# A graph attention layer on one core: TensorE's warm-up moved, small VectorE work spread over ScalarE and GpSimd, the last three steps split into halves of four row tiles

## The chip, the cores and the metric

The kernel runs on one core of a Trainium2 chip. The metric is the device time of one execution in microseconds (us). Engines are called TensorE (PE in the profile, its weight loads PEld), VectorE (DVE), ScalarE (ACT), GpSimd (POOL) and SyncE (SP, which issues most DMAs).

## The reference

`x` is 8192 x 128, `adj` a symmetric 0/1 matrix of 8192 x 8192 with some 17 neighbours in a row, `W` 128 x 128, and there are 4 heads of 32 features.

```python
h0 = maximum(layernorm(x), 0)
h = (h0 @ W).reshape(n, 4, 32)
src = einsum('nhd,d->nh', h, a[:32, 0]); dst = einsum('nhd,d->nh', h, a[32:, 0])
e = src[:, :, None] + dst.T[None]          # n x heads x n
e = where(e > 0, e, 0.2 * e); e = where(adj > 0, e, -9e15)
out = einsum('nhm,mhd->nhd', softmax(e), h).reshape(n, 128)
return x + layernorm(out) * gamma + beta
```

## The kernel before

**The idea.** Where `src + dst` is positive, exp(e) is a product of a row factor and a column factor; where it is negative it is another such product, with the slope 0.2. So the kernel needs only masks of zeros and ones (in fp8), and multiplies them on TensorE with prepared column weights. It works in `BLOCKS` = 8 blocks of 1024 output rows (`IB` = 8 row tiles of 128, one PSUM bank each) and, in each block, `NT` = 64 steps, one for each tile of 128 columns: `STEPS` = 512.

**The head (once).** Eight loads of x (8 tiles each). For each: `stats_of` (VectorE, L587 and L591), `rstd_of` (GpSimd, L521 to L527), eight Relu activations into `hn` (ScalarE, L895), eight transpositions on TensorE (`turn_rows`, L999), a copy by VectorE to `hnT` (L625), and sixteen fp32 matmuls against `Wsb` and the small `WA` (L1012, L1013; each is two passes in the profile). ScalarE copies the result from PSUM to `haug` and `sd` (L902, L904) and only then (`h_copied`) may TensorE write the next group there. TensorE's order is its program's: `turn_rows(st+1)` comes ahead of the matmuls of group `st`. Before this loop it transposes W (L981), makes `WARM[0]` = 5 idle matmuls of the identity (L985), waits for the copy of W's transpose, makes `WA` (L990), waits for its copy (`wa_copied`) and makes `WARM[1]` = 12 more idle matmuls, whose results nobody reads.

**From the head to the first block.** TensorE transposes `sd` broadcast along the columns into eight half banks (L1021, numbered q = 0 to 7), which ScalarE copies to `s_first` (L912), and then into `psturn` (L1026), which VectorE copies (L664) for a store to DRAM. VectorE reduces maxima (L638 to L640), GpSimd takes the maximum over the partitions (L544), VectorE derives `negd` and `steep` from `sd` (L641, L642) and the biases, ScalarE makes eight Exp activations (L916, L917) and `coefs` (L920). Then the column weights are made in groups of `WG` = 4 tiles: `scale` (VectorE, L742), `high` (ScalarE, L933), `low` (VectorE, L749); two groups ahead of the first step, the other fourteen in steps 0 to 55 of block 0. GpSimd sums the tiles of `haug` over the eight groups (L535, `sum_tiles`); the last of these sums is made behind L544. TensorE multiplies the eight tile sums with ones (L1033, `hsum_made`), VectorE copies the result (L868) and splits it into three bf16 parts (`mean_parts`, L841 to L848); TensorE needs them at step 6, and VectorE waits for them ahead of `masks(2)`.

**A step t.** VectorE and ScalarE compare `s_rows` with the column's value for the four heads, one instruction of 1024 elements for each head: `signs(t)` at L769 (VectorE, the heads of `dve_signs(t)`) and L949 (ScalarE, the other heads, into the same buffer, `DEEP` = 4 steps deep). `masks(t)` (VectorE, L783) ands them with the edges that a DMA has transposed, into one of `NMASK` = 3 buffers. In every second step VectorE also turns 1 MB of `adj` into bytes (`edges`, L613). `products(t)` on TensorE makes, for each of the 8 row tiles, one matmul of 264 columns (L1089), three of 132 (L1092) and two of 66 (L1095, L1097). VectorE's order in a step is `scale` if due, `signs(t+1)`, `edges`, `masks(t)`, `low` if due.

```python
            return [0] if t % 2 == 0 or t % 8 == 7 else [0, 1]   # dve_signs(t)
```

**The end of a block.** `copy_sums` (ScalarE, L962) copies row tile by row tile from PSUM, each as soon as `tile_done` says so (the last with `masks_used`). `finish_rows(b, q, stage)` (VectorE, L808 to L832, GpSimd's power at L570 and L572) normalizes four row tiles (q = 0 or 1) in stages 0 to 9. Behind the last block all stages stand in a row: stages 0 to 6 of q = 0, the same of q = 1, then stages 8 and 9 of each, and a store.

Of the kernel before, what the change touches and what calls it, by code (L numbers as in the profile page):

```python
# [9 lines left out]
def bass_gat_preln_kernel(nc, x, adj, W, a, gamma, beta, out):  # L10
# [27 lines left out]
    P = 128  # L38
# [43 lines left out]
    MEAN_K = 6  # L82
    WARM = 5, 12
    FIRST_G = 2
# [4 lines left out]
    with ctx:  # L89
# [257 lines left out]
        def dve_signs(t):  # L347

            return [0] if t % 2 == 0 or t % 8 == 7 else [0, 1]

# [141 lines left out]
        def _(pool):  # L492
# [52 lines left out]

            sum_tiles(PSTEPS - 1)
            pool.wait_ge(consts_loaded, 32)
# [15 lines left out]
            takes = fast(pool)  # L563
            with pool.If(takes > 0):

                for b in range(BLOCKS):
                    for q in range(2):
                        buf = rows_last if b == BLOCKS - 1 and q == 1 else rows_buf
                        pool.wait_ge(rows_step[q], b * 9 + 7)
                        nc.gpsimd.tensor_tensor(buf["var"], buf["mv"][:, :, 1], epsc[:, 0:HB], ALU.add).then_inc(var_made, 1)  # L570
                        pool.wait_ge(var_made, b * 2 + q + 1)
                        nc.gpsimd.tensor_tensor(buf["rstd"], buf["var"], mhalf[:, 0:HB], ALU.pow).then_inc(rows_step[q], 1)  # L572
# [7 lines left out]
        def _(dve):  # L580
# [59 lines left out]
            nc.vector.tensor_reduce(small[:, 2 * H:2 * H + 1], hmax, axis=AX.X, op=ALU.max).then_inc(col_max, 1)  # L640
            nc.vector.tensor_scalar(negd[:, :, :].rearrange("p t h -> p h t"), sd[:, H:2 * H, :], -1.0, None, ALU.mult)  # L641
            nc.vector.tensor_scalar(steep[:, :, :].rearrange("p t h -> p h t"), sd[:, H:2 * H, :], -STEEP, None, ALU.mult).then_inc(steep_made, 1)  # L642

# [18 lines left out]
            edges(AHEAD_U - 2)  # L662
            dve.wait_ge(s_turned, 1)
            nc.vector.tensor_copy(sd_st, psturn[:, 0:4 * P].rearrange("p (k n) -> p k n", n=P)).then_inc(s_copied, 1)  # L664
            edges(AHEAD_U - 1)
# [65 lines left out]
            with dve.If(takes > 0):  # L731
# [25 lines left out]

                dve.wait_ge(coefs_made, 1)


# [75 lines left out]

                def mean_parts():

                    dve.wait_ge(hsum_copied, 1)
                    step = chain_on(dve, dve_step)  # L840
                    nc.vector.tensor_copy(mean_rows[0:32].rearrange("p h c -> p (h c)"), hsum[0:32])  # L841
                    step(nc.vector.tensor_copy(part16, hsum[:, :]))
                    step(nc.vector.tensor_tensor(split[:, 0], hsum[:, :], part16, ALU.subtract))
                    nc.vector.tensor_copy(mean_rows[32:64].rearrange("p h c -> p (h c)"), split[32:64, 0])
                    step(nc.vector.tensor_copy(part16, split[:, 0]))
                    step(nc.vector.tensor_tensor(split[:, 1], split[:, 0], part16, ALU.subtract))
                    dve.sem_clear(dve_step)
                    nc.vector.tensor_copy(mean_rows[64:96].rearrange("p h c -> p (h c)"), split[64:96, 1]).then_inc(mean_made, 1)  # L848

                signs(0)  # L850
                for t in range(STEPS):
# [14 lines left out]
                    masks(t)  # L866
                    if t == 0:
                        nc.vector.tensor_copy(hsum[:, :], phsum).then_inc(hsum_copied, 1)  # L868
                    if t == 1:
                        mean_parts()  # L870
                    if g < WSTEPS and t % WG == WG - 1:
# [15 lines left out]
        def _(act):  # L887
# [20 lines left out]
            for h in range(H):  # L908
                for half in range(2):
                    q = 2 * h + half  # L910
                    act.wait_ge(first_turned, q + 1)
                    nc.scalar.activation(s_first[:, h, half * 4 * P:(half + 1) * 4 * P], pfirst[q][:, :], ACT.Copy).then_inc(first_copied, 1)  # L912

            act.wait_ge(bias_made, 1)
            for h in range(H):
# [3 lines left out]
            act.wait_ge(y_made, 1)  # L919
            nc.scalar.activation(coefs[:, :, :].rearrange("p t h -> p h t"), yv, ACT.Exp, scale=SLOPE - 1.0).then_inc(coefs_made, 1)  # L920
            def general():
                with act.Fori(0, NT * H) as m:

                    act.wait_ge(gen_logits, m + 1)
                    nc.scalar.activation(probs, logits, ACT.Exp, bias=neg_max, accum_out=denom).then_inc(gen_probs, 1)
# [52 lines left out]
        def _(pe):  # L978
# [3 lines left out]
            def warm(n):  # L982

                for _ in range(n):
                    nc.tensor.matmul(pwarm[:, 0:P], ident[:, :], ident[:, :], start=True, stop=True)  # L985

            warm(WARM[0])
            pe.wait_ge(wt_copied, 1)
            pe.wait_ge(a_loaded, 16 * 2 * H)
            nc.tensor.matmul(pmisc[:, F:F + 2 * H], WT, Asd, start=True, stop=True).then_inc(wa_made, 1)  # L990
            pe.wait_ge(wa_copied, 1)

# [8 lines left out]

            warm(WARM[1])
            turn_rows(0)
            for st in range(PSTEPS):
                if st + 1 < PSTEPS:
                    turn_rows(st + 1)

                pe.wait_ge(hnT_copied, st + 1)
                if st >= 1:
                    pe.wait_ge(h_copied, st)  # L1010
                for t in range(PG):
                    nc.tensor.matmul(ph[t // 4][:, (t % 4) * F:(t % 4 + 1) * F], hnT[:, st % 2, t], Wsb, start=True, stop=True)  # L1012
                    last = nc.tensor.matmul(psd[:, t * 2 * H:(t + 1) * 2 * H], hnT[:, st % 2, t], WA, start=True, stop=True)  # L1013
                last.then_inc(h_made, 1)
            for h in range(H):
                for half in range(2):
                    q = 2 * h + half
                    if q == 4:
                        pe.wait_ge(h_copied, PSTEPS)
                    for t in range(4):  # L1020
                        last = nc.tensor.transpose(pfirst[q][:, t * P:(t + 1) * P],  # L1021
                                                   sd[:, h, 4 * half + t:4 * half + t + 1].broadcast_to([P, P]), ident[:, :])
                    last.then_inc(first_turned, 1)
            pe.wait_ge(first_copied, 1)
# [5 lines left out]
            pe.wait_ge(first_copied, 3)  # L1030
            pe.wait_ge(tiles_summed, PSTEPS - 1)
            for t in range(PG):
                last = nc.tensor.matmul(phsum, ones[:, :], tile_sums[:, t].rearrange("p h c -> p (h c)"),  # L1033
                                        start=t == 0, stop=t == PG - 1)
            last.then_inc(hsum_made, 1)
# [30 lines left out]
            with pe.If(takes > 0):  # L1066
                pe.wait_ge(tiny_made, 4)

                def products(t):

# [5 lines left out]
                    pe.wait_ge(masks_made, t + 1)  # L1076
                    for it in range(IB):
                        cols = slice(it * P, (it + 1) * P)
# [20 lines left out]
                        if k == NT - 1 and it < IB - 1:  # L1099
                            last.then_inc(tile_done, 1)  # L1100
                    last.then_inc(masks_used, 1)

                for t in range(STEPS):
                    products(t)
            with pe.Else():
# [22 lines left out]
```

## Time and profile before

| | us |
|---|---|
| median of 3 runs | 1621.05 |
| lowest and highest of them | 1616.3, 1621.11 |
| the profiled execution | 1624.13 |
| its span, first to last instruction | 1622.2 |
| mean granted TensorE clock (1 is full speed) | 0.987 |

Times in rows are us from the span's start. In the profile, a row of the timeline is one instruction or a run of alike ones (xN), with start and length, the engine, the line, what is written from what, and in brackets the idle time ahead of it with what ended it. A matmul's length contains its way through the array, so that neighbours overlap: for the pace one takes the distance of starts.

### The profile page before, as it was taken

What the parts mean: (1) busy time and instruction counts of PE and PEld (TensorE: products, weight loads), DVE (VectorE), ACT (ScalarE), POOL (GpSimd) and SP (SyncE); (2) the same over time, 40 slices, a digit from 0 to 9 for tenths busy, and PEclk for the clock granted to TensorE, in tenths of its full rate; (3) what the DMA queues carried; (4) which work ended last, traced back from release to release, by engine and by line L of the source; (5) the groups of instructions that cost most, each with busy time, mean ns of one, the idle gap of its engine ahead of it and who ended that gap; (6) DMA issues with size and microseconds to landing.
All of it is one profiled execution on the core that took longest, in us unless ns stands there. A gap on an engine that the chain in (4) does not pass through costs nothing. (4 is left out here: it accounts for less than half of the span.)

```text
span 1622.2 us, 55469 instructions
## 1 busy us (share of the span) xinstructions
PE 1538.5 (95%) x25049; PEld 1461.0 (90%) x25049; DVE 1538.4 (95%) x2064; ACT 1500.4 (92%) x1548; POOL 125.1 (8%) x88
## 2 busy tenths in 40 slices
PE   7788889999999999999999999999999999999995
PEld 6688889999999999999999998999989999999995
DVE  6799999999989999999999998999989999999996
ACT  6699999999999999999999998999989999999993
POOL 6300000011000110010100110000100101001200
PEclk9799999999999999999999999999999999999998
DMA  6668899999998999988999899889998999999860
GB/s 187 169 160 225 193 238 225 230 232 249 262 247 226 234 233 265 260 222 225 257 264 223 227 251 273 219 225 253 230 265 235 238 228 258 268 232 227 218 159 15
DMA packets 370671, 366.89 MB, mean 226 GB/s; under 512 B 275840, under 2 KB 301312, under 8 KB 370432
## 3 DMA queue, kind: packets, MB, share of 16 engines
q1 hardware_dynamic: 369392, 362.80, 88.9%
q8 instruction: 197, 3.23, 0.8%
q10 hardware_dynamic: 1040, 0.52, 0.1%
q14 instruction: 42, 0.34, 0.1%
HBM read 291.70 MB, written 4.46 MB: 183 GB/s over the span
## 5 line engine op out<-in xcount | busy, mean ns | idle before, releaser
L1092 PE MATMUL psum<-weights,maskB 128*128 128x132 f16 x12288 | 1405.7, 223 | 0.0
L1089 PE MATMUL psum<-weights,edge_cols 128*128 128x264 f16 x4096 | 1142.2, 279 | 45.3 <-DVE maskB L783 43.9
L1092 PEld LDWEIGHTS psum<-weights,maskB 128*128 128x128 fp8e4 x12288 | 1053.3, 98 | 66.9
L1097 PE MATMUL psum<-weights,maskB 128*128 128x66 f16 x4096 | 803.9, 196 | 0.0
L1095 PE MATMUL psum<-weights,maskB 128*128 128x66 f16 x4096 | 796.7, 195 | 0.0
L949 ACT ACTIVATE below<-hbig,steep 128x1024 fp8e4<-128x1024 f32 x672 | 704.5, 1142 | 33.0 <-DVE maskB L783 31.8
L949 ACT ACTIVATE below<-s_first,steep 128x1024 fp8e4<-128x1024 f32 x672 | 705.4, 1140 | 27.5 <-DVE maskB L783 26.0
L783 DVE TENSOR_TENSOR maskB<-below,edge_cols 128x2048 uint16<-128x2048 uint16 x512 | 625.8, 1222 | 48.7 <-issue 23.5
L1089 PEld LDWEIGHTS psum<-weights,edge_cols 128*128 128x128 fp8e4 x4096 | 401.8, 98 | 53.3 <-DVE maskB L783 25.8
L1097 PEld LDWEIGHTS psum<-weights,maskB 128*128 128x128 fp8e4 x4096 | 400.7, 98 | 0.0
L1095 PEld LDWEIGHTS psum<-weights,maskB 128*128 128x128 fp8e4 x4096 | 395.0, 96 | 0.0
L613 DVE TENSOR_SCALAR region<-region 128x2048 uint8<-128x2048 f32 x256 | 316.6, 1237 | 0.0
L769 DVE TENSOR_SCALAR below<-hbig,negd 128x1024 uint8<-128x1024 f32 x352 | 255.5, 750 | 0.0
L769 DVE TENSOR_SCALAR below<-s_first,negd 128x1024 uint8<-128x1024 f32 x352 | 254.6, 747 | 0.0
L570 POOL TENSOR_TENSOR hbig<-hbig,epsc 128x4 f32<-128x4 f32 x15 | 32.7, 2179 | 1449.7 <-DVE hbig L824 1449.7
L572 POOL TENSOR_TENSOR hbig<-hbig,mhalf 128x4 f32<-128x4 f32 x15 | 53.2, 3545 | 1.2
L962 ACT ACTIVATE hbig<-psum 128x495 f32<-128x495 f32 x64 | 30.8, 584 | 11.7 <-PE psum L1097 11.7
L1012 PE MATMUL psum<-below 128*128 128x128 f32 x128 | 31.3, 338 | 4.6 <-ACT sd L904 4.1
L895 ACT ACTIVATE weights<-weights,below 128x128 f32<-128x128 f32 x64 | 25.4, 488 | 8.4 <-POOL below L527 8.4
L1012 PEld LDWEIGHTS psum<-below 128*128 128x128 f32 x128 | 21.3, 209 | 6.2 <-issue 5.4
L902 ACT ACTIVATE hbig<-psum 128x512 f32<-128x512 f32 x16 | 8.7, 595 | 18.4 <-PE psum L1013 18.4
L808 DVE TENSOR_TENSOR hbig<-hbig 128x924 f32<-128x924 f32 x16 | 17.9, 1118 | 7.0 <-ACT hbig L962 7.0
(103 smaller groups left out, 385.0 us busy)
## 6 DMA issues: line engine op xcount, KB each, us to landing
region<-in_adj_dram SPq DMA_DIRECT2D x256, 1024.0 KB, 7.8
hbig<-sd_scratch SPq DMA_DIRECT2D x16, 512.0 KB, 6.5
s_first<-sd_scratch SPq DMA_DIRECT2D x12, 512.0 KB, 6.4
edge_cols<-region SPq DMA_TRANSPOSE x256, 7.6
x_res<-in_x_dram SPq DMA_DIRECT2D x8, 512.0 KB, 6.8
out_dram<-x_res SPq DMA_DIRECT2D x16, 256.0 KB, 6.5
weights<-in_x_dram SPq DMA_DIRECT2D x7, 512.0 KB, 7.1
weights<-in_x_dram ACTq DMA_DIRECT2D x1, 512.0 KB, 4.2
```

The costliest lines, as they stand in the source:

```text
L570: nc.gpsimd.tensor_tensor(buf["var"], buf["mv"][:, :, 1], epsc[:, 0:HB], ALU.add).then_inc(var_made, 1)
L572: nc.gpsimd.tensor_tensor(buf["rstd"], buf["var"], mhalf[:, 0:HB], ALU.pow).then_inc(rows_step[q], 1)
L613: nc.vector.tensor_scalar(rows8[:, u % NROW], adj_in[:, u % NADJ], 0.0, MINUS, ALU.is_gt, ALU.mult).then_inc(edges_made, 1)
L769: last = nc.vector.tensor_scalar(below8[:, t % DEEP, h], s_rows[b % 2][:, h], negd[:, k:k + 1, h], PLUS, ALU.is_lt, ALU.mult)
L783: nc.vector.tensor_tensor(maskB16[:, t % NMASK], below16[:, t % DEEP], cols16[:, group % 2, j].unsqueeze(1).broadcast_to([P, H, BI // 2]), ...
L949: last = nc.scalar.activation(below[:, t % DEEP, h], s_rows[b % 2][:, h], ACT.Sigmoid, bias=steep[:, k:k + 1, h], scale=-STEEP, saturate=F ...
L962: nc.scalar.activation(sums[:, it], acc_f[it], ACT.Copy).then_inc(acc_copied, 1)
L1012: nc.tensor.matmul(ph[t // 4][:, (t % 4) * F:(t % 4 + 1) * F], hnT[:, st % 2, t], Wsb, start=True, stop=True)
L1089: nc.tensor.matmul(acc_u[it][:, ::2], edge_cols[:, group % 2, j, cols], weights_all[:, k, ::2], start=k == 0, stop=False, skip_group_check ...
L1092: nc.tensor.matmul(acc[it][:, h::H], maskB[:, t % NMASK, h, cols], w[:, h::H], start=False, stop=False, skip_group_check=True)
L1095: nc.tensor.matmul(acc[it][:, 2 * H - 1::H], mB, w[:, 2 * H - 1:3 * H:H], start=False, stop=False, skip_group_check=True)
L1097: last = nc.tensor.matmul(acc[it][:, H - 1:2 * H:H], mB, w[:, H - 1::3 * H], start=False, stop=False, skip_group_check=True)
```

## The change

- TensorE: 18 idle matmuls directly behind W's transposition, none behind `WA`. The wait for `wa_copied` moves behind `turn_rows(1)`, ahead of the first group's matmuls. The transpositions for q = 0 and 1 (L1021) move ahead of the last group's matmuls.
- The sum over the tiles: the last group's tiles go to TensorE directly (8 more matmuls into `phsum`), and GpSimd's last `sum_tiles` goes.
- `negd`, `steep`, the copy of `psturn` and the copy of `phsum` go from VectorE to ScalarE, the last two behind `coefs` and, for `phsum`, behind a wait for `hsum_made`; `mean_parts` goes to GpSimd.
- `dve_signs`: in steps 5, 21, 37 and 53 ScalarE makes one comparison more and VectorE one less.
- The last `TAIL` = 3 steps: row tiles 0 to 3 of all three steps first, then row tiles 4 to 7 of all three.

```diff
-    WARM = 5, 12
+    TAIL = 3
+    WARM = 18
...
-            return [0] if t % 2 == 0 or t % 8 == 7 else [0, 1]
+            return [0] if t % 2 == 0 or t % 8 == 7 or t < NT and t % 16 == 5 else [0, 1]
...
-            sum_tiles(PSTEPS - 1)
...
             with pool.If(takes > 0):
+                pool.wait_ge(hsum_copied, 1)
+                step = chain()
+                step(nc.gpsimd.tensor_copy(mean_rows[0:32].rearrange("p h c -> p (h c)"), hsum[0:32]))
+                step(nc.gpsimd.tensor_copy(part16, hsum[:, :]))
+                step(nc.gpsimd.tensor_tensor(split[:, 0], hsum[:, :], part16, ALU.subtract))
...
-            nc.vector.tensor_scalar(negd[:, :, :].rearrange("p t h -> p h t"), sd[:, H:2 * H, :], -1.0, None, ALU.mult)
-            nc.vector.tensor_scalar(steep[:, :, :].rearrange("p t h -> p h t"), sd[:, H:2 * H, :], -STEEP, None, ALU.mult).then_inc(steep_made, 1)
...
-            dve.wait_ge(s_turned, 1)
-            nc.vector.tensor_copy(sd_st, psturn[:, 0:4 * P].rearrange("p (k n) -> p k n", n=P)).then_inc(s_copied, 1)
...
-                    if t == 0:
-                        nc.vector.tensor_copy(hsum[:, :], phsum).then_inc(hsum_copied, 1)
-                    if t == 1:
-                        mean_parts()
...
+            nc.scalar.activation(negd[:, :, :].rearrange("p t h -> p h t"), sd[:, H:2 * H, :], ACT.Copy, scale=-1.0)
+            nc.scalar.activation(steep[:, :, :].rearrange("p t h -> p h t"), sd[:, H:2 * H, :], ACT.Copy, scale=-STEEP).then_inc(steep_made, 1)
             act.wait_ge(bias_made, 1)
...
+            act.wait_ge(s_turned, 1)
+            nc.scalar.activation(sd_st, psturn[:, 0:4 * P].rearrange("p (k n) -> p k n", n=P), ACT.Copy).then_inc(s_copied, 1)
+            act.wait_ge(hsum_made, 1)
+            nc.scalar.activation(hsum[:, :], phsum, ACT.Copy).then_inc(hsum_copied, 1)
...
-            warm(WARM[0])
+            warm(WARM)
...
-            pe.wait_ge(wa_copied, 1)
...
-            warm(WARM[1])
             turn_rows(0)
             for st in range(PSTEPS):
                 if st + 1 < PSTEPS:
                     turn_rows(st + 1)
+                else:
+                    for q in range(2):
+                        first_rows(q)
+                if st == 0:
+                    pe.wait_ge(wa_copied, 1)
...
-            pe.wait_ge(tiles_summed, PSTEPS - 1)
+            for t in range(NT - PG, NT):
+                nc.tensor.matmul(phsum, ones[:, :], hbig[:, t * H * HA:(t + 1) * H * HA], start=t == NT - PG, stop=False)
+            pe.wait_ge(tiles_summed, PSTEPS - 2)
...
-                for t in range(STEPS):
-                    products(t)
+                for t in range(STEPS - TAIL):
+                    products(t, range(IB)).then_inc(masks_used, 1)
+                for its in (range(IB // 2), range(IB // 2, IB)):
+                    for t in range(STEPS - TAIL, STEPS):
+                        last = products(t, its)
+                        if its[-1] == IB - 1:
+                            last.then_inc(masks_used, 1)
```

## Rows read from the trace of the kernel before

**Rows 1.** Page, busy time of each engine and its share of the span.

```profile
PE 1538.5 (95%) x25049; PEld 1461.0 (90%) x25049; DVE 1538.4 (95%) x2064; ACT 1500.4 (92%) x1548; POOL 125.1 (8%) x88
```

**Rows 2.** Windows: stretch, length, busy of PE, PEld, DVE, ACT, POOL; clock, DMA, GB/s.

```profile
100.00:110.00 10.00, 9.57 (x154) 9.07 (x155) 9.96 (x14) 10.00 (x11) 0.00 (x0) 1.00 0.86 238
...
300.00:500.00 200.00, 197.16 (x3284) 186.94 (x3282) 193.02 (x241) 191.99 (x189) 11.39 (x4) 1.00 0.97 246
```

**Rows 3.** Waits in 84 to 200 us: waiter <- awaited: total, times, longest.

```profile
PE psum L1089 <- DVE maskB L783: 16.2, 9, 5.1
```

**Rows 4.** Timeline, 0 to 24 us, TensorE and ScalarE.

```profile
3.79 2.34 PE L985 MATMUL psum<-ident 128*128 128x128 f32 x10
...
10.24 3.19 ACT L895 ACTIVATE weights<-weights,below 128x128 f32<-128x128 f32 x8 [7.61 <-POOL below L527]
...
11.71 5.49 PE L985 MATMUL psum<-ident 128*128 128x128 f32 x24 [3.46 <-DVE below L599]
...
14.25 6.27 ACT L895 ACTIVATE weights<-weights,below 128x128 f32<-128x128 f32 x16 [0.83 <-POOL below L527]
...
16.99 2.38 PE L999 MATMUL psum<-ident,weights 128*128 128x128 f32 x16
...
19.88 0.49 PE L1012 MATMUL psum<-below 128*128 128x128 f32 x2 [0.51 <-DVE below L625]
```

**Rows 5.** Timeline, 48 to 68 us, TensorE alone.

```profile
48.94 1.07 PE L999 MATMUL psum<-ident,weights 128*128 128x128 f32 x8
50.47 0.46 PE L1012 MATMUL psum<-below 128*128 128x128 f32 x2 [0.46 <-ACT sd L904]
...
55.56 0.77 PE L1012 MATMUL psum<-below 128*128 128x128 f32 x2 [1.38 <-ACT sd L904]
...
62.38 5.32 PE L1021 MATMUL psum<-ident,sd 128*128 128x128 f32 x32
```

**Rows 6.** Windows, TensorE alone: stretch, length, busy, granted clock, DMA, GB/s.

```profile
54.00:56.00 2.00, 0.62 (x5) 0.87 1.23 256
...
60.00:62.00 2.00, 2.00 (x10) 0.50 1.28 57
...
66.00:68.00 2.00, 2.00 (x20) 1.00 0.00 0
```

**Rows 7.** TensorE's idle matmuls, then `turn_rows`: lengths in ns, min/median/max.

```profile
L985 PE MATMUL psum<-ident x34: 420/422/581, 3.8 to 16.8; 128*128 128x128 f32 x34
...
L999 PE MATMUL psum<-ident,weights x64: 272/273/422, 17.0 to 49.7; 128*128 128x128 f32 x64
```

**Rows 8.** Timeline, 65 to 85 us.

```profile
65.98 2.56 ACT L912 ACTIVATE s_first<-psum 128x512 f32<-128x512 f32 x5 [0.17 <-PE psum L1021]
66.07 0.40 DVE L642 TENSOR_SCALAR steep<-sd 128x256 f32<-128x256 f32 x1
...
70.29 0.68 ACT L920 ACTIVATE coefs<-below 128x256 f32<-128x256 f32 x1
...
71.94 4.78 DVE L742 TENSOR_TENSOR maskB<-hbig,feat 128x528 f32<-128x528 f32 x4
...
73.73 2.42 POOL L535 TENSOR_TENSOR x_res<-x_res,hbig 128x1056 f32<-128x1056 f32 x1 [7.10 <-issue]
...
83.58 1.22 DVE L783 TENSOR_TENSOR maskB<-below,edge_cols 128x2048 uint16<-128x2048 uint16 x1
```

**Rows 9.** Timeline of VectorE, 84 to 111 us.

```profile
86.71 0.21 DVE L841 CAST mean_rows<-hsum 32x132 bf16<-32x132 f32 x1
...
88.61 1.42 DVE L769 TENSOR_SCALAR below<-s_first,negd 128x1024 uint8<-128x1024 f32 x2
...
95.36 1.33 DVE L742 TENSOR_TENSOR x_res<-hbig,feat 128x528 f32<-128x528 f32 x2
```

**Rows 10.** Timeline, 1603 us to the end.

```profile
1603.24 3.91 ACT L962 ACTIVATE hbig<-psum 128x495 f32<-128x495 f32 x8 [10.93 <-PE psum L1097]
1605.38 1.12 DVE L808 TENSOR_TENSOR hbig<-hbig 128x924 f32<-128x924 f32 x1 [7.02 <-ACT hbig L962]
```

More of the change, by code:

```diff
@@ L564, in _ @@
             with pool.If(takes > 0):
+                pool.wait_ge(hsum_copied, 1)
[3 more added lines that the diff above has]
+                step(nc.gpsimd.tensor_tensor(split[:, 0], hsum[:, :], part16, ALU.subtract))
+                step(nc.gpsimd.tensor_copy(mean_rows[32:64].rearrange("p h c -> p (h c)"), split[32:64, 0]))
+                step(nc.gpsimd.tensor_copy(part16, split[:, 0]))
+                step(nc.gpsimd.tensor_tensor(split[:, 1], split[:, 0], part16, ALU.subtract))
+                nc.gpsimd.tensor_copy(mean_rows[64:96].rearrange("p h c -> p (h c)"), split[64:96, 1]).then_inc(mean_made, 1)
+                pool.sem_clear(pool_step)
                 for b in range(BLOCKS):
@@ L758, in _ @@
                 dve.wait_ge(coefs_made, 1)
+                dve.wait_ge(steep_made, 1)
                 def signs(t):
@@ L835, in finish_rows @@
                         last.then_inc(rows_step[q], 1)
[L837 to L848, printed above, removed]
                 signs(0)
@@ L1000, in turn_rows, with first_rows @@
                 last.then_inc(hn_turned, 1)
-            warm(WARM[1])
+            def first_rows(q):
+                h, half = divmod(q, 2)
+                for t in range(4):
+                    last = nc.tensor.transpose(pfirst[q][:, t * P:(t + 1) * P],
+                                               sd[:, h, 4 * half + t:4 * half + t + 1].broadcast_to([P, P]), ident[:, :])
+                last.then_inc(first_turned, 1)
             turn_rows(0)
@@ L1014, in _ @@
                 last.then_inc(h_made, 1)
[L1015 to L1023, printed above, removed]
+            for q in range(2, 2 * H):
+                if q == 4:
+                    pe.wait_ge(h_copied, PSTEPS)
+                first_rows(q)
             pe.wait_ge(first_copied, 1)
@@ L1030, in _ @@
             pe.wait_ge(first_copied, 3)
-            pe.wait_ge(tiles_summed, PSTEPS - 1)
+            for t in range(NT - PG, NT):
+                nc.tensor.matmul(phsum, ones[:, :], hbig[:, t * H * HA:(t + 1) * H * HA], start=t == NT - PG, stop=False)
+            pe.wait_ge(tiles_summed, PSTEPS - 2)
             for t in range(PG):
                 last = nc.tensor.matmul(phsum, ones[:, :], tile_sums[:, t].rearrange("p h c -> p (h c)"),
-                                        start=t == 0, stop=t == PG - 1)
+                                        start=False, stop=t == PG - 1)
             last.then_inc(hsum_made, 1)
@@ L1067, in _, with products @@
                 pe.wait_ge(tiny_made, 4)
-                def products(t):
+                def products(t, its):
                     b, k = divmod(t, NT)
@@ L1076, in products @@
                     pe.wait_ge(masks_made, t + 1)
-                    for it in range(IB):
+                    for it in its:
                         cols = slice(it * P, (it + 1) * P)
@@ L1100, in products @@
                             last.then_inc(tile_done, 1)
-                    last.then_inc(masks_used, 1)
-                for t in range(STEPS):
-                    products(t)
+                    return last
+                for t in range(STEPS - TAIL):
[5 more added lines that the diff above has]
+                            last.then_inc(masks_used, 1)
             with pe.Else():
```

## The prediction

> **What bounds the kernel now.** I read the page first, then the windows by stage, the waits, and the timeline of each edge of the program. The page gives TensorE and VectorE 95% each [rows 1], which settles nothing. The windows split it: in block 0 VectorE is busy 9.96 of 10 us and TensorE 9.57, from 300 us on TensorE 197.2 of 200 and VectorE 193.0 [rows 2]; between 84 and 200 us TensorE waits 16.2 us for `masks` [rows 3]. So in block 0 a microsecond saved on VectorE ahead of step 56 (where `scale` and `low` end) moves the end by one, and later one saved there is worth nothing. ScalarE is as full at 100 to 110 us (10.00 of 10) [rows 2]. The head is a chain through TensorE and ScalarE: one group of x takes 55.56 - 50.47 = 5.09 us [rows 5]. The tail is VectorE's alone.
>
> **TensorE's pace in the head.** The clock column reads 1.00 from the start, but lengths show another level: an idle matmul took 420 ns, a transposition of the same size 272 [rows 7], and ten idle ones in 2.34 us are (2.34 - 0.42) / 9 = 0.213 us apart [rows 4], against (1.07 - 0.27) / 7 = 0.114 for the transpositions at 48.94 [rows 5]. So the first 17 us ran at the lower level, 1.2 GHz. 24 idle matmuls from 11.71 and the transpositions behind them, without a pause, brought the full one, which lasted to 54 us. There a pause began (55.56 - 1.38 = 54.18), after 3.7 us of matmuls, and the granted clock fell to 0.50 in it [rows 5, 6]. The last group then took 62.38 - 55.56 = 6.82 us at 1.2 GHz, though TensorE made no pause at all: the clock was still 0.50 at 60 to 62 us. Only transpositions back to back brought it back, by 66 us [rows 5, 6]. So that work leaves the clock where it finds it. At 2.4 GHz the same group takes 5.09 less 1.07 for the transpositions less 0.46 of waiting, 3.56 us [rows 5].
>
> **Part 1, the warm-up.** 18 idle matmuls are 36 passes from about 3.8 us: 7.7 us at 0.213, less once the clock rises, so they end between 9 and 11.5. `WA` follows at once. What is next on TensorE are the transpositions of the first x group, whose Relu ends at 10.24 + 3.19 = 13.43, and of the second, at 14.25 + 3.19 = 17.44 (ScalarE's waits there are for x and the statistics, untouched) [rows 4]. Before, idle matmuls ran up to 17 us and the transpositions stood dense behind them. Now TensorE pauses some 2 to 4 us, works 1.1, and pauses 2.9 us more (14.5 to 17.44). The pause at 54 us cost the clock with more work ahead of it than these have. So I expect 1.2 GHz from 17.44 us on, and each group then is 1.8 us of transpositions (eight at twice 0.114 us) and 6.82 of matmuls like those that ran without a rise from 55.56 on: 8.6 us instead of 5.09. Whether transpositions and matmuls in turn bring the clock back no row shows; the bounds are a rise at once and none. At the lower clock the first group's matmuls start at 17.44 + 1.8 = 19.2 (before 19.88) and the last end at 19.2 + 7 x 8.6 + 6.8 = 86.2 instead of 62.38 [rows 4, 5]: **+23.8 us**. If the clock holds: start at 17.44 + 1.07 = 18.5, **-1.4**; and the two sets of first transpositions (1.07) fill the pause at 54 us, so the last group takes 3.56 instead of 6.82, **-3.3** [rows 5].
>
> The Trainium skill (TensorE: Matmul & The Clock Gate, "HAM oscillation — how this bites in real kernels") says that idle gaps between bursts re-throttle TensorE and that the next burst starts cold. The trace agrees at 54 us; by that rule too the second set of transpositions starts at 1.2 GHz.
>
> **Part 2, from the head to masks(2).** Measured from the end of the last group (62.38). ScalarE's eight copies end 0.2 to 0.7 us earlier, since four of their sources are ready (before, to 68.54). `negd` and `steep` are 2 activations of 128x256: below, VectorE's 0.40; above, `coefs`' 0.68, the same engine and shape; I take 0.5 each, +1.0 ahead of the Exps, where VectorE had them behind GpSimd's maximum and they cost nothing [rows 8]. VectorE's copy of `psturn` goes, but it then waits for the Exps: `scale` starts as before, within 0.4. Its four `scale` took 4.78 us while GpSimd's sum of 2.42 us ran in them, and two take 1.33 elsewhere [rows 8, 9]: without that sum 2.7, **-2.1**. ScalarE gets the two copies (about 0.6 and 0.3) and the wait for `hsum_made` ahead of its table load: 32 passes are 3.4 us at full pace, 6.8 at half, behind the transpositions' end at about 68, so `high` starts 1 us later or, at half pace, up to 4; but the last `high` waited for the last `scale` (76.7) before, and now ends at about 76.2. So step 0's `masks` starts 2.2 us earlier in the one case, 1 us later in the other. Behind it `mean_parts` leaves VectorE (88.61 - 86.71 = 1.9 us) and the copy with it (0.2): **-2.1** [rows 9]. On GpSimd its seven instructions are each between 0.21 (VectorE's) and 2.42 us (GpSimd's with 8 times the elements) [rows 8, 9], by size nearer 0.4: 3 us, 17 at most, behind 14 us from the copy to `masks(2)`. Together -4.3, with bounds -1 and -4.6; I take **-4.0**.
>
> The Trainium skill (GPSIMD Engine Reference, "Specifications") says that GpSimd shares its SBUF interfaces with VectorE's instructions of two SBUF inputs; the four `scale` are such, and the trace agrees (4.78 against 2.7 us).
>
> **Part 3, four comparisons.** Two take 1.42 us [rows 9], so one at most 0.71, four 2.8. ScalarE, full at 100 to 110 us, starts only 1 us earlier while VectorE gains 4 and one comparison more falls on it at step 5; around step 7 VectorE waits for it, by my count 0.9 us. I take **-2.0**, bounds 0 and -2.8.
>
> **Part 4, the tail.** A row tile takes TensorE 0.36 us: six matmuls each, 3284 of them in 197.2 us [rows 2]. Tile 0's last matmuls stood 7 tile times ahead of the end (tiles 1 to 7 of the last step); now 3 of the third step's first half and 3 x 4 of the second half, 15, follow them. So the first four tiles are complete 8 x 0.36 = 2.9 us earlier. ScalarE's copies keep their pace (3.91 us for 8), VectorE's stages 0 to 6 start at 1602.5 instead of 1605.38 [rows 10] and are followed by the second half without a gap, as its copies end at 1606.7 and the first half at 1607.4. Masks of the last step are needed 2.8 us earlier and were ready in time. **-2.8**; bounds -2 and -2.9.
>
> **The sum,** against the profiled execution's 1624.13 (span 1622.2): 23.8 - 4.0 - 2.0 - 2.8 = +15.0, 1639.1. That execution is 3.1 above the median 1621.05; less this, **1636**.
>
> **Rivals.**
> (A) The forecast: 1.2 GHz through the whole head. For it: the fall at 54 us after a shorter pause, the 6.8 us without a rise. Against: no row has transpositions and matmuls mixed at the lower clock. Chance 0.58. Its own range is 1629 to 1640.
> (B) Faster: the clock survives both pauses, or rises with the second set. Then -1.4 - 3.3 - 4.0 - 2.0 - 2.8 = -13.5: 1610.6, less 3.1 is 1607. It decides on one thing, the clock at 17.4 to 19 us. For it: the full level outlasted short waits of 0.46 us all through the head. Chance 0.27.
> (C) The clock rises in the head after n groups, in one of the sets of transpositions between them: 1607 + 3.5n. At n = 4 nothing is gained or lost. 1611 to 1629; chance 0.15, of it 0.06 faster, 0.04 same, 0.05 slower.
> (D) Within any of these ScalarE becomes block 0's bound (up to 2.8 us back) or `hsum_made` comes late (3 us back). They shift a case, they don't turn one.
>
> **How the numbers follow.** 0.3% is 4.9 us, about what a measurement here can tell from none. Slower: 0.58 + 0.05 and a little for (D) in (C), 0.61; faster 0.27 + 0.06 = 0.33; same 0.06. As both signs hold much, the range must reach (B): 1606 to 1640.
>
> **What would show it.** Matmul lengths of `turn_rows` from 17.4 us (0.42 against 0.27), the distance of one group's first matmul to the next (8.6 against 5.1 us), and the end of the last group (86 against 57.7). Then from there to the first `masks` (19 us against 21.2), four `scale` in 2.7, `masks(2)` 5.4 behind the first instead of 7.5, VectorE's wait for ScalarE at step 7, and L808 starting 3 us ahead of TensorE's end. It is wrong above all if the second pause doesn't cost the clock, or mixed work at 1.2 GHz brings it back early.

## The result, and the profile after

The changed kernel took 1609.86 us (median of 5, 1608.33 to 1612.71) against 1620.25 before: ratio 0.9943, 95% interval 0.9924 to 0.9962. On another chip, six more executions had the median 1606.57, ratio 0.9912 (0.9893 to 0.9930). So it is 0.6 to 0.9% faster. The forecast was 1636, 0.9% slower; the time lies beside rival (B)'s 1607, but the head is that of rival (C), so (B)'s number was met by luck.

The page after, engines' busy time, answers to [rows 1]:

```profile
PE 1541.0 (96%) x25067; PEld 1464.7 (91%) x25067; DVE 1530.7 (95%) x2049; ACT 1503.6 (93%) x1556; POOL 123.4 (8%) x94
```

TensorE's timeline of the head after, against [rows 4, 5]:

```profile
3.85 6.97 PE L981 MATMUL psum<-ident 128*128 128x128 f32 x36
10.66 0.29 PE L986 MATMUL psum<-below 128*128 128x8 f32 x2
13.50 1.97 PE L994 MATMUL psum<-ident,weights 128*128 128x128 f32 x8 [2.56 <-ACT weights L885]
17.47 1.97 PE L994 MATMUL psum<-ident,weights 128*128 128x128 f32 x8 [2.00 <-ACT weights L885]
19.24 0.64 PE L1019 MATMUL psum<-below 128*128 128x128 f32 x2
...
27.66 0.64 PE L1019 MATMUL psum<-below 128*128 128x128 f32 x2
...
34.35 1.95 PE L994 MATMUL psum<-ident,weights 128*128 128x128 f32 x8
36.09 0.63 PE L1019 MATMUL psum<-below 128*128 128x128 f32 x2
...
60.40 1.07 PE L1001 MATMUL psum<-ident,sd 128*128 128x128 f32 x8
61.92 0.46 PE L1019 MATMUL psum<-below 128*128 128x128 f32 x2 [0.46 <-ACT sd L894]
```

and the clock beside it (windows of TensorE: stretch, length, busy, granted clock, DMA share, GB/s), against [rows 6]:

```profile
12.00:14.00 2.00, 0.50 (x3) 0.78 1.20 290
24.00:26.00 2.00, 2.00 (x12) 0.50 1.03 414
34.00:36.00 2.00, 2.00 (x12) 0.50 0.01 4
36.00:38.00 2.00, 2.00 (x16) 0.75 0.00 0
38.00:40.00 2.00, 2.00 (x20) 1.00 0.00 0
```

As forecast, the clock fell in the first pause (0.78 in 12 to 14), both sets of transpositions took 1.97 us instead of 1.07, and the first groups are 27.66 - 19.24 = 8.42 us apart. Then comes what was not forecast: at 37.0 us, 0.7 us behind the end of the fourth set of transpositions (34.35 + 1.95 = 36.3), the clock is back, and from there a group takes 5.09 us. The last group ends at 65.64 us, 3.1 later than before (62.52), and not 24 later. The two sets of first transpositions fill the old pause at 60.4, and the last group runs at full level.

VectorE from the first `scale` to `masks(2)`, and GpSimd's split of the mean beside it, against [rows 8, 9]:

```profile
75.00 2.66 DVE L748 TENSOR_TENSOR maskB<-hbig,feat 128x528 f32<-128x528 f32 x4
...
84.41 1.22 DVE L790 TENSOR_TENSOR maskB<-below,edge_cols 128x2048 uint16<-128x2048 uint16 x1
...
87.34 1.62 DVE L776 TENSOR_SCALAR below<-s_first,negd 128x1024 uint8<-128x1024 f32 x2
...
90.87 1.23 DVE L790 TENSOR_TENSOR maskB<-below,edge_cols 128x2048 uint16<-128x2048 uint16 x1 [0.67 <-POOL mean_rows L573]
```

```profile
75.17 0.68 POOL L568 CAST maskB<-hsum 128x132 bf16<-128x132 f32 x1
86.76 0.96 POOL L569 TENSOR_TENSOR maskB<-hsum,maskB 128x132 f32<-128x132 f32 x1 [10.90 <-issue]
...
90.55 0.29 POOL L573 CAST mean_rows<-maskB 32x132 bf16<-32x132 f32 x1
```

One wait ahead of these rows is new. VectorE, which has its own maxima ready, waits for GpSimd's maximum over the partitions (the first line is before, the other two after):

```profile
66.66 0.15 DVE L645 TENSOR_SCALAR small<-small 128x1 f32<-128x1 f32 x1 [0.19 <-POOL small L544]
...
70.32 0.15 DVE L653 TENSOR_SCALAR small<-small 128x1 f32<-128x1 f32 x1 [1.27 <-POOL small L545]
```

```profile
69.87 0.42 POOL L545 PARTITION_ALL_REDUCE small<-small  x1 [5.59 <-DVE small L650]
```

And the tail, ScalarE's copies and VectorE's first stage, against [rows 10]:

```profile
1589.25 2.01 ACT L958 ACTIVATE hbig<-psum 128x495 f32<-128x495 f32 x4 [8.08 <-PE psum L1101]
1591.39 1.12 DVE L815 TENSOR_TENSOR hbig<-hbig 128x924 f32<-128x924 f32 x1 [4.18 <-ACT hbig L958]
...
1593.46 2.01 ACT L958 ACTIVATE hbig<-psum 128x495 f32<-128x495 f32 x4 [2.20 <-PE psum L1101]
```

Reading the starts of `masks` in both profiled executions splits their difference of 14.0 us (1608.2 - 1622.2). The columns are the two profiled executions of the kernel before and the two of the changed kernel; the last row is at once a warning:

| stretch, us | before | before again | after | after again |
|---|---|---|---|---|
| start to the last group's end | 62.5 | 59.4 | 65.6 | 62.6 |
| from there to `masks(2)` | 28.6 | 28.7 | 25.2 | 24.8 |
| `masks(2)` to `masks(56)` | 176.0 | 176.0 | 173.4 | 173.4 |
| `masks(511)` to the end | 25.1 | 25.1 | 22.2 | 22.2 |
| `masks(56)` to `masks(511)` | 1330.0 | 1323.9 | 1321.7 | 1324.8 |

The second to fourth rows are the change: -3.3 to -3.9, -2.65 and -2.8 us. The last row is VectorE's and TensorE's run through blocks 1 to 7, which waits at the starts of groups of 8 steps for transposed edges (VectorE's waits there are 42.1 us in the first profile of before, 38.1 in the second, 36.6 in the first of the changed kernel). It scatters between 1318 and 1330 in the sixteen profiled executions of all kernels of this document, and the first profile of before is the slowest of them. 8.3 of the 14.0 us are this row. It may not be chance alone: the six profiles of before and of the kernels built on it lie at 1323.9 to 1330.0 (mean 1326.3), the ten of the changed kernel and its variants at 1318.0 to 1326.9 (mean 1321.8). None of the four parts alone shows such a step (1324.3 to 1327.5), and why it should come with the change stays open.

### The profile page after: what moved, and what is told of

It reads as the page before. It is cut to its first block and busy times, and to the rows that moved or that the text cites. A ratio compares the mean times of both kernels' runs of the same rounds, so it can differ in the third digit from the quotient of the medians.

```text
span 1608.2 us, 55504 instructions
## 1 busy us (share of the span) xinstructions
PE 1541.0 (96%) x25067; PEld 1464.7 (91%) x25067; DVE 1530.7 (95%) x2049; ACT 1503.6 (93%) x1556; POOL 123.4 (8%) x94
## 5 line engine op out<-in xcount | busy, mean ns | idle before, releaser
L945 ACT ACTIVATE below<-s_first,steep 128x1024 fp8e4<-128x1024 f32 x676 | 709.2, 1143 | 22.2 <-DVE maskB L790 20.9
L580 POOL TENSOR_TENSOR hbig<-hbig,epsc 128x4 f32<-128x4 f32 x15 | 25.5, 1699 | 1425.1 <-DVE hbig L831 1425.1
L1019 PEld LDWEIGHTS psum<-below 128*128 128x128 f32 x128 | 23.7, 231 | 3.3 <-issue 3.3
L1020 PEld LDWEIGHTS psum<-below 128*128 128x128 f32 x128 | 23.6, 229 | 0.0
```

The costliest lines, as they stand in the source:

```text
L945: last = nc.scalar.activation(below[:, t % DEEP, h], s_rows[b % 2][:, h], ACT.Sigmoid, bias=steep[:, k:k + 1, h], scale=-STEEP, saturate=F ...
```

## The experiments

Ratios are to before's runs on the same chip; the rows come from four chips, so rows are best compared by ratio. "Head" is the end of the last group's matmuls in the profiled execution, and the last column counts the groups that ran at 1.2 GHz from start to end.

| kernel | median (range), us | ratio, 95% interval | head, us | groups of 8.4 us |
|---|---|---|---|---|
| before again | 1620.03 (1613.5 to 1622.5) | 1.0002, 0.9988 to 1.0016 | 59.4 | 0 |
| changed, again | 1606.57 (1603.6 to 1609.6) | 0.9912, 0.9893 to 0.9930 | 62.6 | 1 |
| changed, old warm-up | 1604.33 (1601.8 to 1607.4) | 0.9902, 0.9881 to 0.9923 | 58.7 | 0 |
| changed, none | 1604.80 (1604.4 to 1610.8) | 0.9915, 0.9894 to 0.9936 | 59.5 | 0 |
| changed, none, again | 1610.29 (1599.8 to 1618.0) | 0.9943, 0.9920 to 0.9965 | 59.2 | 0 |
| changed, first pause filled | 1607.00 (1603.6 to 1608.8) | 0.9912, 0.9893 to 0.9932 | 65.8 | 2 |
| changed, second pause filled | 1601.55 (1601.0 to 1602.5) | 0.9883, 0.9859 to 0.9906 | 58.6 | 0 |
| changed, both filled | 1598.75 (1594.4 to 1599.9) | 0.9868, 0.9845 to 0.9891 | 57.7 | 0 |
| changed, longer set | 1604.18 (1603.3 to 1606.1) | 0.9912, 0.9896 to 0.9927 | 62.4 | 0 |
| both filled, split on VectorE | 1602.45 (1598.2 to 1605.7) | 0.9903, 0.9878 to 0.9929 | 57.8 | 0 |
| before + head | 1621.55 (1618.2 to 1628.2) | 1.0014, 0.9999 to 1.0029 | 65.8 | 2 |
| before + small work | 1611.76 (1610.5 to 1614.4) | 0.9950, 0.9933 to 0.9967 | 58.6 | 0 |
| before + comparisons | 1617.75 (1611.3 to 1625.3) | 0.9989, 0.9971 to 1.0006 | 59.5 | 0 |
| before + tail | 1613.97 (1610.7 to 1617.7) | 0.9967, 0.9952 to 0.9982 | 58.5 | 0 |

### How far one execution can be trusted

The kernel before, once more:

> The kernel before, unchanged, timed against itself and profiled once more. Theory 1 (most of the 9 us that the two profiled executions differ by in blocks 1 to 7 is chance in when the transposed edges land, and the profiled execution of before was a slow one): a ratio within 0.3% of 1, a profile whose times of the masks differ from the first one's by some us in blocks 1 to 7, and a head that ends at 62.4 or 3.3 earlier, by whether the clock falls in the pause at 54 us. Theory 2 (the change itself takes 9 us out of blocks 1 to 7): the new profile repeats the first within 2 us there.

Theory 1 for this kernel. This execution took 1614.9 us; its blocks 1 to 7 are 6 us shorter and its head 3 us shorter than the first profile's. What the forecast took as the pattern of before, a fall of the clock at 54 us with a whole group at half pace behind it, was the worst of what it does: here the last group started at 54.2 and took 5.2 us, and the first began at 18.55, not 19.88. Three of the parts tested below leave this head as it is. With the comparisons it looks like this one; with the small work and with the tail the clock did not fall in the pause at all, and the last group ended at 58.6 and 58.5 us (windows of TensorE in "before + small work"; the granted clock is the 1.00 behind the brackets):

```profile
54.00:56.00 2.00, 1.14 (x10) 1.00 1.15 180
56.00:58.00 2.00, 2.00 (x21) 1.00 0.95 274
```

So the old head ends at 58.5 to 62.5 us in five profiles. The changed kernel, once more:

> The changed kernel once more, unchanged. In its two profiled heads so far (its own and that of its head alone) the granted clock fell at 13 us and came back at 37 us, after two groups of 8.4 us. Theory 1 (that is what the pauses bring in every execution, by the program's own rhythm): again 2 slow groups, last group's end at 65.6 us, median 1608 to 1611. Theory 2 (it is chance from one execution to the next): another number of slow groups, from none to four.

Theory 2: one slow group instead of two. The clock fell later, in the second pause (0.83 at 15 to 16 us), and came back at 29.3 us, 1.6 us behind the end of the third set. The mean granted clock of the single executions scatters as well: 0.985 (that of the profile with two slow groups) or 0.988 in the first five, 0.987 (that with one) to 0.990 in the six of the second time.

### The place and number of idle matmuls

```diff
-            warm(WARM)
+            warm(5)
...
+            pe.wait_ge(wa_copied, 1)
+            warm(12)
             turn_rows(0)
```

> The changed kernel with the idle matmuls as before: 5, then the wait for the copy of WA, then 12. Theory 1 (the new place lets the clock fall at 13 us, and the groups then run at 1.2 GHz until about 37 us): the first group's matmuls start at 19.9 at full level, the last group ends at 58 to 59 instead of 65.5 us, and the kernel is 4 to 7 us faster than the changed one (about 1604). Theory 2 (the clock's level in the head is hidden by other work): the time stays within 2 us of the changed kernel's.

Theory 1 in the head: the first group started at 19.3 at full level and the last ended at 58.7 us. In the time it is not settled. By the ratios (0.9902 against 0.9943 and 0.9912) the old place is 6.6 us faster than the new one was in its first runs and 1.6 us faster than in its second, and that second difference lies within the intervals. And no idle matmuls at all (`WARM = 0`), twice:

> The changed kernel without any idle matmul (no result depends on them). Theory 1 (whatever level the 18 idle matmuls bring is lost again in the pauses before the second set of transpositions): the same as the changed kernel within 2 us, with the rise at about the same place (30 to 45 us). Theory 2 (the idle matmuls bring the later rise forward): the groups stay at 1.2 GHz longer, the last group ends at up to 86 us and the kernel is up to 20 us slower.

> The changed kernel without any idle matmul, once more. Theory 1 (the clock came back within the first group by chance): the number of slow groups differs from the first look (less than one, last group's end at 59.5), and the median lies near the changed kernel's 1609. Theory 2 (18 idle matmuls that are followed by a pause are worse than none): again under one slow group, a median near 1605, 4 to 5 us below the changed kernel's on the same chip.

In the head neither theory of the first of these two held: both profiled executions started the first group at 1.2 GHz and had the clock back within it, at 21.1 and 20.7 us (5.85 and 5.75 us to the next group), not at 30 to 45. In the time the two disagree: the medians are 1604.8 and 1610.3, and the second has the widest range of all, 1599.8 to 1618.0. So 18 idle matmuls followed by a pause buy nothing here that none don't; that they are worse is not shown. That the place of the clock's return changes from one execution to the next rests on the two profiles of the changed kernel, not on these two, which agree.

Then the pauses are filled: both, the first alone by `warm(9)`, the second alone by `warm(11)`:

```diff
+            warm(9)
             turn_rows(0)
+            warm(11)
             for st in range(PSTEPS):
```

> The changed kernel with the two pauses filled: 9 more idle matmuls ahead of the first set of transpositions and 11 between the first and the second. Theory 1: the clock rises at 7 to 10 us and holds; the first group's matmuls start at 18.5 to 19, the last group ends at 57.7 to 58.5 us, 7 us earlier than in the changed kernel; time about 1603. Theory 2 (filling delays the transpositions as the old warm-up did): the first group's matmuls start at 20 us or later and the gain over the changed kernel is under 3 us.

> The changed kernel with only the first pause filled, by 9 idle matmuls ahead of the first set of transpositions; the pause of 3 us between the two sets stays. Theory 1 (the second pause alone costs the clock): the second set and the first groups run at 1.2 GHz, last group's end at 62 to 66 us, median 1606 to 1610. Theory 2 (the clock outlasts one pause if it was not preceded by another): the last group ends at 57.7 to 59 us, median about 1599 to 1602.

> The changed kernel with only the second pause filled, by 11 idle matmuls between the two sets of transpositions; the pause of 2.6 us behind the 18 idle matmuls stays. Theory 1 (any pause of 2.5 us costs the clock, and 4 us of dense work bring it back only partly in time): the set of 11 runs partly at 1.2 GHz, delaying the second set by 1 to 2 us; the first group starts at 19.5 to 21 and the last ends at 59 to 62 us; median 1602 to 1606. Theory 2 (what stands right ahead of the groups decides alone): the last group ends at 58 us and the median is that of both pauses filled, 1599.

TensorE's timeline of the head with both filled:

```profile
3.83 6.24 PE L981 MATMUL psum<-ident 128*128 128x128 f32 x36
9.91 0.29 PE L986 MATMUL psum<-below 128*128 128x8 f32 x2
10.05 2.25 PE L981 MATMUL psum<-ident 128*128 128x128 f32 x18
13.53 1.10 PE L994 MATMUL psum<-ident,weights 128*128 128x128 f32 x8 [1.22 <-ACT weights L885]
14.46 2.62 PE L981 MATMUL psum<-ident 128*128 128x128 f32 x22
17.46 1.09 PE L994 MATMUL psum<-ident,weights 128*128 128x128 f32 x8 [0.38 <-ACT weights L885]
18.39 0.39 PE L1021 MATMUL psum<-below 128*128 128x128 f32 x2
```

The sets keep 1.1 us, the first group starts at 18.39 and the last ends at 57.67: what rival (B) called for. The median, 1598.75, is 4 us less than the 1603 that was expected. With the first alone filled, the second set is slow again and the head is that of the changed kernel:

```profile
13.49 1.10 PE L994 MATMUL psum<-ident,weights 128*128 128x128 f32 x8 [1.87 <-ACT weights L885]
17.44 1.97 PE L994 MATMUL psum<-ident,weights 128*128 128x128 f32 x8 [2.85 <-ACT weights L885]
```

With the second alone, 22 passes at 1.2 GHz and then at 2.4 delay the second set by 1 us, and nothing more:

```profile
13.44 1.91 PE L994 MATMUL psum<-ident,weights 128*128 128x128 f32 x8 [3.95 <-ACT weights L885]
15.15 3.49 PE L981 MATMUL psum<-ident 128*128 128x128 f32 x22
18.47 1.04 PE L994 MATMUL psum<-ident,weights 128*128 128x128 f32 x8
```

So the pause right ahead of the groups decides, as the second theory of the last run had it, though its clock did fall in the first pause and came back at 17.0 us, within the 22 passes. Both filled is the fastest version here, 1.3% under before and, by the ratios, 7 to 12 us under the changed kernel. Of its 2.4 us over the second alone (0.9868 against 0.9883) 1 us is head; the rest lies in the scatter.

### What brings the clock back

```diff
                     pe.wait_ge(wa_copied, 1)
+                    warm(8)
```

> The changed kernel with 8 more idle matmuls between the second set of transpositions and the first group's matmuls; both pauses stay. Theory 1 (a dense stretch, not the group's matmuls, brings the clock back; a set of eight is at its edge and misses at times): the stretch of 1.7 + 3.4 us at 1.2 GHz brings it back in it or within the first group, no second slow group; the first group starts at 21 to 22.7 us and the last ends at 59.5 to 62 us; median 1603 to 1606, with less scatter than without any idle matmul. Theory 2 (the clock comes back at a time of its own after the fall, whatever runs): 1 to 3 slow groups as in the changed kernel, last group's end 65 to 69 us, median 1610 or more.

```profile
17.50 1.97 PE L994 MATMUL psum<-ident,weights 128*128 128x128 f32 x8 [1.88 <-ACT weights L885]
19.27 3.62 PE L981 MATMUL psum<-ident 128*128 128x128 f32 x16
22.68 0.63 PE L1020 MATMUL psum<-below 128*128 128x128 f32 x2
```

```profile
22.00:23.00 1.00, 1.00 (x7) 0.50 1.03 414
23.00:24.00 1.00, 1.00 (x9) 0.73 1.03 414
```

Theory 1: a longer dense stretch brought the clock back 0.9 us into the first group, 62.4 us was the head's end, and five executions lie within 2.8 us. It stands against a return at a fixed time after the fall, and so do the profiles together: from the fall to the return it was 10.2 us here, 13.7 in the changed kernel's second profile, 20.5 with the first pause filled, 23.9 in its first profile and in "before + head". In all seven profiled heads that reached the groups at 1.2 GHz the return came 0.6 to 1.6 us behind the end of a dense stretch: once behind this long one, twice behind the second set of transpositions, once behind the third and three times behind the fourth. That the set does it, and not something else that recurs with the groups, is likely and not shown.

### The parts, each alone on the kernel before

> The kernel before with the change's head alone: the 18 idle matmuls behind W's transposition, the later wait for the copy of WA, and the first two sets of transpositions of sd ahead of the last group. Theory 1 (the new place of the idle matmuls costs about 5 us against the old one, by the pace of the first groups, and the filled pause gives 3.3 back where the clock used to fall): between 1619 and 1625, against about 1620 before. Theory 2 (the head's change is what gains): 1612 or less.

> The kernel before with the small work alone moved: negd, steep, both copies to ScalarE, the split to GpSimd, the last tiles' sum to TensorE. Theory 1: 2 to 4.3 us faster (four scale in 2.7 instead of 4.8 us; the split's 1.9 us gone from VectorE, less what ScalarE's added work delays), about 1617. Theory 2 (GpSimd's split is held up while VectorE works and TensorE's mean comes late, and ScalarE becomes the bound): no gain within 1 us.

> The kernel before with four comparisons of block 0 moved to ScalarE alone. Theory 1: 2.0 to 2.7 us faster (four steps of 0.67 in the time of the masks, at steps 5, 21, 37 and 53), about 1617.5. Theory 2 (ScalarE has no room, VectorE waits for it): no gain, and VectorE's waits for ScalarE in block 0 grow by as much.

> The kernel before with the last three steps split in halves alone. Theory 1: 2.8 us faster, VectorE's first stage of the last block starting 2.8 us earlier against TensorE's end, about 1617. Theory 2 (the second half of the tail is bound by ScalarE's copies, or the masks of the last step come late): under 1.5 us.

The product of the four ratios is 0.992, between the changed kernel's 0.9943 and 0.9912: nothing speaks against the parts adding, within intervals of 0.3% each. "By the ratio" is against 1619.84, before's median on this chip.

The head is no gain (+2.3 us by the ratio, interval -0.2 to +4.7). Its profile is worse than that: `masks(2)` starts at 96.0 us, against 91.1 and 88.2 in the two profiles of before. The filled pause kept the clock, but what it gave came through only in part. VectorE waited 0.91 us for GpSimd's maximum and 0.95 us for TensorE's matmuls with ones, and from the last group to `masks(2)` it took 30.2 us instead of 28.6. "Before + tail", whose clock did not fall at 54 us either, shows the same (1.22 us for the maximum; 29.9).

The comparisons give 2.65 us in the masks' times (`masks(2)` to `masks(56)` 173.3 us instead of 176.0), and -1.8 by the ratio, with an interval (-4.7 to +1.0) that doesn't exclude nothing. The tail gives 2.8 us in the trace, the same in every kernel that has it, and 5.3 by the ratio (2.9 to 7.8). The small work gives 8.1 by the ratio (5.3 to 10.9), more than the 2 to 4.3 that were expected. In the trace it is 3.3 us from the last group to `masks(2)` against before's 28.6, but there the last group had been slow. Against "before + tail", whose head ended within 0.1 us of its own, it is 29.9 - 25.3 = 4.6 us. Both ratios are more than the traces show; one profiled execution of each can't tell where the rest is, and it stays open.

The split of the mean alone, back on VectorE with both pauses filled:

> The kernel with both pauses filled, and the split of the mean back on VectorE behind the masks of step 1. Theory 1 (GpSimd's seven small instructions are held up by VectorE's two-input and two-port work until it has a gap, lengthen VectorE's comparisons beside them and cost as much as a third of what they save): the masks of step 2 start 1.9 us later than with the split on GpSimd, less 0.5 to 0.9 us for the slower comparisons and the wait, so 1.0 to 1.4 us later against the last group's end; median 1599 to 1601. Theory 2 (the move costs nothing): 1.9 us later.

Theory 1: `masks(2)` starts at 83.77 instead of 82.45, with a head that ends 0.1 us later, so 1.2 us later and not 1.9. GpSimd's `tensor_tensor` was ready behind 75.9 us in the changed kernel and ran at 86.76. In the ten profiles with the split there it stood 8.6 to 11.0 us; in eight it began from 0.1 us ahead of the start of `masks(0)` to 0.6 behind it, in the other two (the changed kernel's first and the first without idle matmuls) 0 to 0.6 us behind that of `masks(1)`, and only in these two did `masks(2)` wait for the split (0.67 us). So its start goes with that of a `masks`, not with a time of its own; what released it isn't shown. Two comparisons beside it took 1.62 us instead of 1.42. The medians (1602.45 against 1598.75, on different chips, with overlapping intervals) can't tell the theories apart.

## Why the prediction was wrong, point by point

- **What bounds the kernel:** right. Block 0's saving on VectorE came through to the last tenth (2.65 us for four comparisons of 0.66).
- **TensorE's pace in the head:** the "24 idle matmuls from 11.71" are 24 passes, of 12 matmuls. "So that work leaves the clock where it finds it" was read from one group of 6.8 us and carries the step that failed.
- **Part 1, the fall:** right. The clock fell in the first or second pause in both profiled executions of the changed kernel, and the second set ran at 1.2 GHz.
- **Part 1, the length:** this is the step that failed. "Each group then is 1.8 us of transpositions and 6.82 of matmuls like those that ran without a rise" priced all eight groups at 8.6 us, +23.8. Measured: 8.42 us a group, as said, but only for two groups in one execution and one in the other. Then the clock came back while transpositions and matmuls took turns, and the groups ran at 5.09 us. The head ended at 65.6 and 62.6 us, not 86.2; the old head ends at 58.5 to 62.5. The row of before showed matmuls of a group alone. The forecast named this gap ("no row shows") and then took the end of the bounds instead of weighing it: with no row for the mix, (A) had no claim to 0.58 against (C)'s 0.15.
- **Part 1, the base:** the fall at 54 us with its slow last group was read from one execution as the kernel's pattern. The second execution lost 1.6 us there, not 3.3, and two of the three other profiles with this head lost nothing. And what the filled pause saves comes through only in part, since VectorE then waits for GpSimd's maximum.
- **Part 2:** -3.3 to -3.9 against -4.0. The four `scale` took 2.66 us, as said. ScalarE's `negd` and `steep` came 0.45 us apart. Two things were not seen. VectorE waited 1.27 us for GpSimd's maximum (0.19 before): in no profile did that start sooner than 5.6 us behind GpSimd's last sum. "`scale` starts as before, within 0.4" came true (9.4 us behind the last group's end in both) because the work that left VectorE paid for this wait, which is luck. And GpSimd's split stood for 11 us beside a busy VectorE and made `masks(2)` wait 0.67 us.
- **Part 3:** -2.65 against -2.0. No wait of VectorE for ScalarE stands in 84 to 200 us; the 0.9 us at step 7 did not come.
- **Part 4:** -2.8 against -2.8, copies and stages where they were put.
- **The sum** without part 1 was -8.8; the traces show -8.8 to -9.4. With part 1 at one to two slow groups, (C) gives 1610.5 to 1614; measured 1606.6 and 1609.9. The rest is of the size by which blocks 1 to 7 differ, for which the prediction has no term.

The Trainium skill (TensorE: Matmul & The Clock Gate, "HAM oscillation — how this bites in real kernels") says that idle gaps between bursts re-throttle TensorE and that the next burst starts cold. The traces agree for the second set of transpositions (1.97 us in both profiles of the changed kernel). They don't for the first: it ran at 1.2 GHz in the first profile, but at full level (1.10 us) behind a pause of 2.96 us in the second. The Trainium skill (GPSIMD Engine Reference, "Specifications") says that GpSimd shares its SBUF interfaces with VectorE's instructions of two SBUF inputs. The traces agree for the four `scale`. In "before + head" GpSimd's sum came later, beside `low` (L749), which took 4.78 us instead of 2.55, while `scale` took 2.56:

```profile
75.96 2.56 DVE L742 TENSOR_TENSOR maskB<-hbig,feat 128x528 f32<-128x528 f32 x4
78.44 4.78 DVE L749 TENSOR_TENSOR weights<-maskB,weights 128x528 f16<-128x528 f32 x4
...
78.04 2.76 POOL L535 TENSOR_TENSOR x_res<-x_res,hbig 128x1056 f32<-128x1056 f32 x1 [7.38 <-issue]
```

For the split that stood, it would fit, and no run here shows that it is the cause.

## What to carry to other kernels

A warm-up of TensorE is worth what stands between it and the work: fill the last pause, with as many idle matmuls as it holds, and the earlier ones matter little (1601.55 us with the last alone filled, 1598.75 with both, 1607.0 with the first alone). Where a state has two levels and one trace shows only pure cases of it, a mixed case deserves a wide spread of chances and not the price of the nearest pure row. And before a row is called the pattern, take a second profile: here two executions of one kernel differed by 9 us, in the clock and in when transfers landed.

## What the runs showed of the hardware

- The matmuls of one group alone (128 and 8 columns in turn, fp32) left the clock at 1.2 GHz for 6.8 us without a pause. Where such groups and sets of eight fp32 transpositions took turns it came back, after 0 to 2 whole groups, in all six heads that ran so; the number differs between executions of one program.
- A GpSimd instruction of 0.9 to 1.6 us with two inputs stood 8.6 to 11.0 us (ten profiles) while VectorE ran `scale`, `low`, comparisons and `edges` back to back; casts of the same size ahead of it ran at once.
- GpSimd's maximum over the partitions started no sooner than 5.6 us behind the end of its sum of 2.4 us, in all sixteen profiles. In the thirteen whose last group ran at full level it came 0.8 to 1.3 us behind VectorE's last maximum, in the other three 0.14.
- The clock column reads 1.00 until the first change in an execution, also where lengths show 1.2 GHz; only the lengths tell there.
